# LoRA-A and the gate loaded second, W in four pieces, and new head lists in an eight-core macaron block

## What was changed

LoRA-A and the gate come in one transfer right behind tile 0's rows and are rounded in two pieces (0 and 1). W comes in four pieces of 128 input columns (2 to 5) ahead of and behind the rows of tile 1, with a semaphore for each of the 13 pieces, and places in the staging buffers fixed by a table. TensorE multiplies W of tiles 0 and 1 piece by piece. The norms of tiles 0 to 2 move from ScalarE to VectorE. The heads of all lists are new; from tile 4's T1 on the TensorE list is as before. Lists of the tail are only wrapped otherwise and are left out here.

```diff
--- before.py
+++ after.py
@@ -52,11 +52,20 @@
 
 
 HALF = KT * D // 2
-PIECE_END = [KT * AG, KT * AG + HALF, O_B, O_K] + [O_K + (i + 1) * HALF for i in range((RES - O_K) // HALF)]
+
+
+PIECE_END = [HALF // D * AG, KT * AG] + [KT * AG + (kt + 1) * D for kt in range(KT)] + [O_K]
+PIECE_END += [O_K + (i + 1) * HALF for i in range((RES - O_K) // HALF)]
 PIECE = [(a, b) for a, b in zip([0] + PIECE_END, PIECE_END)]
-STAGING = 4
-
-DVE_PIECES = (0, 1, 5, 7, len(PIECE) - 1)
+W_PIECE, B_PIECE = 2, 2 + KT
+K_PIECE, V_PIECE, Q_PIECE = (B_PIECE + 1 + 2 * i for i in range(3))
+
+
+STAGE_AT = [("raw0", 0), ("raw0", PIECE_END[0])] + [("skip", kt * D) for kt in range(KT)] + [("raw1", 0)]
+STAGE_AT += [("raw0", 0), ("raw1", D), ("body", 0), ("body", HALF), ("raw0", 0), ("raw1", D)]
+STAGE_AFTER = {K_PIECE: 1, Q_PIECE: K_PIECE, Q_PIECE + 1: K_PIECE + 1}
+
+DVE_PIECES = (0, 1, 10, 12)
 
 
 
@@ -70,43 +79,43 @@
 
 LOW_WEIGHTS_LAST = {"W": (0, 1), "K": (0,), "V": (0,), "Q": (PRE,)}
 PE_STAGE1 = (
-    "warm:0 warm:1 warm:2 warm:3 warm:4 T1:0 warm:5 warm:6 T1:1 warm:7 warm:8 warm:9 warm:10 warm:11 AGh:0  "
-    "AGl:0 Whha:0 AGh:1 T1:2 AGl:1 Whhb:0 Wlha:0 Wlhb:0 Whla:0 TG:0 Whh:1 Wlh:1 Whlb:0 WBh:0 WBl:0 TG:1  "
-    "Whl:1 WBh:1 WBl:1 Bhh:2 Ahh:2 Bhl:2 T1:3 T2:0 Blh:2 Ahl:2 Alh:2 Bhh:3 Bhl:3 Khha:0 Ahh:3 Ahl:3 Alh:3  "
 ...
+    "warm:0 warm:1 warm:2 warm:3 warm:4 warm:5 warm:6 warm:7 warm:8 T1:0 warm:9 warm:10 warm:11 warm:12 AGh:0 Whh0:0 AGl:0 T1:1 Wlh1:0 "
+    "Whh2:0 Wlh2:0 Whh1:0 Whl0:0 Whh3:0 Wlh3:0 Whh0:1 Whh1:1 Whl0:1 TG:0 AGh:1 AGl:1 Wlh1:1 Whl3:0 Whl1:0 Whl2:0 "
+    "Wlh0:0 Whh3:1 Whl2:1 Whh2:1 Wlh0:1 Whl3:1 Wlh2:1 Wlh3:1 WBh:0 WBl:0 TG:1 T1:2 Whl1:1 WBh:1 Bhh:2 WBl:1 T1:3 "
+    "Ahh:2 Bhl:2 T2:0 Blh:2 Ahl:2 Ahh:3 Alh:2 Bhh:3 Khha:0 Khhb:0 Bhl:3 Klha:0 Ahl:3 TG:2 Alh:3 WBh:2 WBl:2 T1:4 "
+    "Blh:3 Klhb:0 Khla:0 Khlb:0 Vhha:0 Vhhb:0 Vlha:0 Vlhb:0 Ahh:4 Bhh:4 T2:1 Vhla:0 Vhlb:0 Ahl:4 Alh:4 TG:3 Bhl:4 "
 ...
 DVE_STAGE1 = (
-    "st1:0 st1:1 st1:2 T1lo:0 T1lo:1 lo:0 lo:1 choice:0 gating:0 choice:1 TGlo:0 gating:1 st1:3 TGlo:1 x1:0  "
-    "st2:0 T1lo:2 x1:1 st2:1 st1:4 T1lo:3 T2lo:0 choice:2 gating:2 lo:5 TGlo:2 x1:2 st2:2 T1lo:4 lo:7  "
-    "choice:3 gating:3 T2lo:1 choice:4 wv:0 st1:5 TGlo:3 T2lo:2 st1:6 gating:4 x1:3 st2:3 T1lo:5 TGlo:4 wv:1  "
 ...
+    "st1:0 norm1:0 lo:0 st1:1 lo:1 T1lo:0 norm1:1 choice:0 gating:0 T1lo:1 st1:2 choice:1 gating:1 TGlo:0 norm1:2 "
+    "st1:3 x1:0 TGlo:1 T1lo:2 st2:0 x1:1 T2lo:0 T1lo:3 st2:1 choice:2 gating:2 st1:4 TGlo:2 x1:2 lo:10 choice:3 "
+    "st2:2 T1lo:4 gating:3 T2lo:1 choice:4 TGlo:3 wv:0 st1:5 gating:4 T2lo:2 x1:3 st2:3 TGlo:4 T1lo:5 wv:1 x1:4 "
 ...
 ACT_STAGE1 = (
-    "norm1:0 T1hi:0 norm1:1 T1hi:1 hi:0 hi:1 norm1:2 hi:2 ex:0 hi:3 TGhi:0 ex:1 TGhi:1 T1hi:2 hi:4 norm1:3  "
-    "norm2:0 hi:5 T1hi:3 T2hi:0 hi:6 ex:2 norm1:4 norm2:1 TGhi:2 hi:7 T1hi:4 ksq:0 ex:3 norm2:2 T2hi:1 hi:8  "
-    "kexp:0 T2hi:2 ex:4 TGhi:3 norm1:5 ksq:1 kexp:1 TGhi:4 norm2:3 T1hi:5 T2hi:3 norm1:6 ksq:2 norm2:4  "
 ...
+    "hi:0 hi:1 hi:2 T1hi:0 hi:3 hi:4 T1hi:1 hi:5 ex:0 hi:6 ex:1 TGhi:0 TGhi:1 T1hi:2 norm1:3 hi:7 norm2:0 T1hi:3 "
+    "hi:8 T2hi:0 hi:9 ex:2 hi:10 TGhi:2 norm1:4 norm2:1 hi:11 ksq:0 T1hi:4 T2hi:1 ex:3 kexp:0 norm2:2 ex:4 T2hi:2 "
 ...
 POOL_STAGE1 = (
-    "rstd1:0 rstd1:1 rstd1:2 lo:2 bias:0 lo:3 resid1:0 resid1:1 resid1:2 lo:4 resid1:3 lo:6 rstd2:0 rstd1:3  "
-    "rstd2:1 kscale:0 rstd1:4 rstd2:2 accw:0 lo:8 kscale:1 resid1:4 accv:0 accw:1 rstd1:5 rstd1:6 kscale:2  "
 ...
+    "rstd1:0 lo:2 rstd1:1 lo:3 lo:4 lo:5 lo:6 bias:0 resid1:0 rstd1:2 resid1:1 rstd1:3 lo:7 rstd2:0 lo:8 resid1:2 "
+    "lo:9 rstd1:4 lo:11 kscale:0 accw:0 rstd2:1 rstd2:2 resid1:3 kscale:1 accv:0 accw:1 rstd2:3 resid1:4 kscale:2 "
 ...
 SP_STAGE1 = (
-    "x:0 x:1 x:2 piece:0 piece:1 piece:2 gbias:0 piece:3 const:0 bias:0 x:3 piece:4 piece:5 piece:6 x:4  "
-    "piece:7 piece:8 piece:9 x:5 x:6 x:7 rec:0 rec:1")
+    "x:0 lora:0 piece:2 x:1 gbias:0 piece:3 piece:4 piece:5 x:2 piece:6 x:3 bias:0 piece:7 piece:8 piece:9 piece:10 x:4 "
+    "const:0 piece:11 piece:12 x:5 x:6 x:7 rec:0 rec:1")
 ...
@@ -310,25 +319,25 @@
         ):
             S[name] = sem(name)
         x_loaded = [sem(f"x{i}_loaded") for i in range(len(x0))]
-        staged = [sem(f"staged{i}") for i in range(STAGING)]
+        staged = [sem(f"staged{i}") for i in range(len(PIECE))]
         raw_loaded = [sem(f"raw{i}_loaded") for i in range(2)]
         out_stored = sem("out_stored")
-        staging = [raw[0], raw[1], skip_all, body_all]
+        staging = {"raw0": raw[0], "raw1": raw[1], "skip": skip_all, "body": body_all}
 
         def piece_in(part, i):
 
-            if i > 2:
+            if i >= B_PIECE:
                 a, b = PIECE[i]
                 return res[:, part, a:b]
             blocks = res[:, part, 0:O_B].rearrange("p (k c) -> p k c", k=KT)
-            return blocks[:, :, 0:AG] if i == 0 else blocks[:, (i - 1) * KT // 2:i * KT // 2, AG:AGW]
+            if i >= W_PIECE:
+                return blocks[:, i - W_PIECE, AG:AGW]
+            return blocks[:, i * KT // 2:(i + 1) * KT // 2, 0:AG]
 
         def staged_piece(i):
-            a, b = PIECE[i]
-            rows = staging[i % STAGING][:, 0:b - a]
-            if i > 2:
-                return rows
-            return rows.rearrange("p (k c) -> p k c", k=KT if i == 0 else KT // 2)
+            (a, b), (name, at) = PIECE[i], STAGE_AT[i]
+            rows = staging[name][:, at:at + b - a]
+            return rows if i >= W_PIECE else rows.rearrange("p (k c) -> p k c", k=KT // 2)
 
         def apart(eng):
 
@@ -416,11 +425,13 @@
             sp.dma_start(x0[n % len(x0)][:, :], x[n * P:(n + 1) * P, :]).then_inc(x_loaded[n % len(x0)], 16)
 
         def sp_piece(sp, i):
-            if i >= STAGING:
-                sp.wait_ge(S["res_hi_ready"], i - STAGING + 1)
-                piece_lo_wait(sp, i - STAGING)
-            a, b = PIECE[i]
-            sp.dma_start(staging[i % STAGING][:, 0:b - a], resident[:, a:b]).then_inc(staged[i % STAGING], 16)
+            if i in STAGE_AFTER:
+                sp.wait_ge(S["res_hi_ready"], STAGE_AFTER[i] + 1)
+                for earlier in range(STAGE_AFTER[i] + 1):
+                    if i == K_PIECE or earlier == STAGE_AFTER[i]:
+                        piece_lo_wait(sp, earlier)
+            (a, b), (name, at) = PIECE[i], STAGE_AT[i]
+            sp.dma_start(staging[name][:, at:at + b - a], resident[:, a:b]).then_inc(staged[i], 16)
 
         def sp_record(sp, f):
             if f < 2:
@@ -436,6 +447,8 @@
         def sp_stage1(sp, name, n):
             if name == "x":
                 sp_x(sp, n)
+            elif name == "lora":
+                sp.dma_start(raw[0][:, 0:KT * AG], resident[:, 0:KT * AG]).then_inc(staged[1], 16)
             elif name == "piece":
                 sp_piece(sp, n)
             elif name == "rec":
@@ -496,6 +509,9 @@
             b, hi = ag_bank(k, n), xt(k, n)[0]
             pe.wait_ge(S[f"xt_hi{SET[k]}"], n + 1)
             for kt in range(KT):
+                if n == 0 and kt % 2 == 0:
+                    pe.wait_ge(S["res_hi_ready"], kt // 2 + 1)
+                    piece_lo_wait(pe, kt // 2)
                 w, cols = ag_cols(kt)
                 pe.matmul(b[:, 0:2 * AG].rearrange("p (h a) -> p h a", h=2), hi[:, cols], res[:, :, w],
                           start=kt == 0, stop=False)
@@ -546,6 +562,12 @@
                 if m > 0:
                     pe.wait_ge(S["eq_ready"], m)
 
+        def pe_weight_wait(pe, kind, piece):
+            if kind == "hl":
+                piece_lo_wait(pe, piece)
+            else:
+                pe.wait_ge(S["res_hi_ready"], piece + 1)
+
         def pe_stage1(pe, name, n):
             m = n - PRE
             if name == "warm":
@@ -558,9 +580,6 @@
                     pe.wait_ge(S["ident_ready"], 2)
                 pe_transpose_norm(pe, 1, n)
             elif name == "AGh":
-                if n == 0:
-                    pe.wait_ge(S["res_hi_ready"], 1)
-                    piece_lo_wait(pe, 0)
                 pe_lora_a_hi(pe, 1, n)
             elif name == "AGl":
                 pe_lora_a_lo(pe, 1, n)
@@ -579,15 +598,14 @@
                     last.then_inc(S["ag_done1"], 1)
             elif name[0] in "WKVQ" and name[1:3] in KIND:
                 matrix, kind, half = name[0], name[1:3], name[3:]
-                kts = {"": range(KT), "a": range(KT // 2), "b": range(KT // 2, KT)}[half]
+                kts = {"": range(KT), "a": range(KT // 2), "b": range(KT // 2, KT),
+                       **{str(kt): range(kt, kt + 1) for kt in range(KT)}}[half]
                 if kind == "hh" and half in ("", "a"):
                     pe_bank_free(pe, matrix, n)
-                if n == 0 or n == PRE and matrix == "Q":
-                    piece = {"W": 1, "K": 4, "V": 6, "Q": 8}[matrix] + (half == "b")
-                    if kind == "hh":
-                        pe.wait_ge(S["res_hi_ready"], piece + 1)
-                    elif kind == "hl":
```

(26 more changed lines are left out.)

## The computation

```python
def _layernorm(x):                       # eps 1e-5, no scale, no shift
    return (x - mean(x)) / sqrt(var(x) + 1e-5)

def ffn(x):                              # W 512x512, eight LoRA experts of rank 16, top 2 by the gate
    base = x @ W.T + b
    gates, idx = softmax_of_top2(x @ gate_w.T + gate_b)
    xA = einsum('nd,erd->ner', x, lora_A)
    delta = einsum('ner,eor->neo', xA, lora_B)
    return base + sum_over_top2(delta[idx] * gates)

def attn(x):                             # _rms is x * rsqrt(mean(x*x) + 1.19e-7)
    q, k, v = split(_rms(x) @ w_qkv.T, 3)
    w = exp(_rms(k))
    y = sigmoid(_rms(q)) * cumsum(w * v, 1) / (cumsum(w, 1) + 1e-6)
    u, g = split(y @ w_swiglu.T, 2)
    return x + (u * silu(g)) @ w_out.T

x = x + 0.5 * ffn(_layernorm(x))         # x: (4, 1024, 512) float32
x = x + attn(_layernorm(x))
x = x + 0.5 * ffn(_layernorm(x))
```

## The kernel as it stood

| what | us |
|---|---|
| time, median of 3 executions | 272.66 (272.65 to 272.68) |
| span of the profiled execution, slowest core | 271.1 (all cores: 270.0 to 271.1) |
| PE busy | 266.9 (98%), 1393 matmul records |
| PEld busy | 227.5 (84%) |
| DVE, ACT, POOL busy | 169.0 (62%), 110.4 (41%), 86.7 (32%) |
| granted TensorE clock, every core | 1.000 |
| chain that ended last | PE 98%, all else 0% |

### Profiler output for the unedited kernel

One profiled execution on the slowest core, in us unless ns is written; L12 is line 12 of the kernel. 1 busy time (PEld: TensorE's weight loads), 2 busy tenths in 40 slices (PEclk: granted clock), 3 DMA queues, 4 the chain that ended last, 5 costly groups with the idle time before them and its releaser, 6 DMA issues.

```text
span 271.1 us, 4134 instructions; the slowest of 8 cores (270.0 to 271.1 us)
## 1 busy us (share of the span) xinstructions
PE 266.9 (98%) x1393; PEld 227.5 (84%) x1393; DVE 169.0 (62%) x404; ACT 110.4 (41%) x207; POOL 86.7 (32%) x161
## 2 busy tenths in 40 slices
PE   8999999999999999999999999999999999999996
PEld 7979998888888988899888888888888888888885
DVE  3678687562878878978733553435544553378973
ACT  2737564452456565566532343332442441112110
POOL 4299879686654564600000000000000000018300
DMA  6987411006001100303333312334222300000003
GB/s 161 272 230 159 145 49 40 0 2 231 2 2 52 64 2 1 117 2 115 118 116 118 116 23 96 116 116 116 58 68 109 116 2 0 1 0 2 0 39 116
DMA packets 6067, 20.98 MB, mean 77 GB/s; under 512 B 928, under 2 KB 1184, under 8 KB 6048
## 3 DMA queue, kind: packets, MB, share of 16 engines
q1 hardware_dynamic: 6048, 20.73, 24.9%
HBM read 19.68 MB, written 1.05 MB: 76 GB/s over the span
## 4 chain that ended last, share of the span: by engine, by line
PE 98%; issue 0%; ACT 0%; POOL 0%; DVE 0%; POOLq 0%
PE bank_pair L476 16%; PE side_b L476 8%; PE bank_u L476 8%; PE bank_pair L685 4%; PE bank_pair L688 4%; PE bank_pair L686 4%; PE bank_g L456 3%; PE bank_pair L456 3%; PE bank_u L456 3%; PE bank_pair L458 3%; PE side_b L458 3%; PE side_b L456 3%; PE bank_u L458 3%; PE bank_g L458 3%; PE bank_pair L457 3%; PE bank_u L457 3%
## 5 line engine op out<-in xcount | busy, mean ns | idle before, releaser
L1314 POOL TENSOR_TENSOR skip<-skip,half_bias 128x512 f32<-128x512 f32 x4 | 5.1, 1291 | 126.8 <-DVE body_tok L956 126.8
L476 PE MATMUL bank_pair<-res,xt_hi 128*128 128x512 f32 (+2 forms) x160 | 35.1, 352 | 0.0
L476 PEld LDWEIGHTS bank_pair<-res,xt_hi 128*128 128x128 f32 x160 | 26.1, 188 | 3.1 <-DVE x L1084 0.5
L933 DVE TENSOR_TENSOR res<-raw,res 128x512 fp32r<-128x512 f32 (+2 forms) x34 | 24.0, 734 | 1.7 <-ACT res L787 1.7
L787 ACT ACTIVATE res<-raw 128x512 fp32r<-128x512 f32 (+2 forms) x36 | 23.4, 683 | 0.0
L1157 DVE SCALAR_TENSOR_TENSOR hid<-hid,bank_pair 128x512 f32<-128x512 f32 x8 | 5.5, 688 | 22.3 <-ACT hid L911 22.2
L476 PE MATMUL bank_pair<-res,xt_lo 128*128 128x512 f32 (+2 forms) x80 | 18.3, 350 | 0.0
L787 ACT ACTIVATE h_hi<-hid 128x512 fp32r<-128x512 f32 x12 | 7.6, 634 | 24.5 <-DVE hid L1163 24.5
L476 PE MATMUL side_b<-res,xt_hi 128*128 128x512 f32 x64 | 17.3, 400 | 0.0
L476 PE MATMUL bank_u<-res,xt_hi 128*128 128x512 f32 x64 | 17.3, 400 | 0.0
L1157 DVE SCALAR_TENSOR_TENSOR hid<-hid,bank_g 128x512 f32<-128x512 f32 x8 | 5.5, 687 | 18.5 <-ACT hid L911 18.4
(11 more groups left out here) (330 smaller groups left out, 744.1 us busy)
## 6 DMA issues: line engine op xcount, KB each, us to landing
raw<-stream SPq DMA_DIRECT2D x16, 768.0 KB, 5.1
raw<-resident SPq DMA_DIRECT2D x5, 512.0 KB, 5.0
x<-x_rows SPq DMA_DIRECT2D x8, 256.0 KB, 3.6
skip<-resident SPq DMA_DIRECT2D x2, 512.0 KB, 6.9
out_rows<-skip SPq DMA_DIRECT2D x3, 256.0 KB, 2.1
body_tok<-resident SPq DMA_DIRECT2D x1, 512.0 KB, 5.3
raw<-resident SPq DMA_DIRECT2D x1, 272.0 KB, 6.2
body_tok<-resident SPq DMA_DIRECT2D x1, 256.0 KB, 9.4
```

What stands on the lines that cost most here:

```text
L476: last = pe.matmul(acc, part[:, kt * P:(kt + 1) * P], res[:, weight, o + kt * step:o + kt * step + width], start=kind == "hh" and kt == 0, ...
L933: dve.tensor_tensor(lo, src, f32(hi), ALU.subtract).then_inc(S[ready], 1)
```

## A guess before measuring

The prediction took TensorE to bound the kernel and summed +0.15 (start and T1:1) - 0.3 (W in pieces) + 0.2 (tight spots) = +0.05 us, so about 272.7 us, no change (within 0.2%: 0.53); range 272.0 to 273.6.

## Measured

Slower: a run takes 0.65% more time than it did.

| what | before | after |
|---|---|---|
| time, median | 272.67 us (272.65 to 272.71) | 274.36 us (274.27 to 274.68) |
| ratio of times | 1 | 1.0065, 95% interval 1.0051 to 1.0079 |
| span of the slowest core, profiled execution | 271.1 | 272.2 |
| span, median of the eight cores | 270.45 | 271.55 |

The change made the kernel slower by 1.7 us. The profiled execution after took 274.68 us by itself. Two executions of the kernel before, 303.3 and 307.0 us with the cores of one die at granted clocks of 0.82 to 0.94, are left out of all that follows.

What follows compares the result with a forecast made beforehand.

Steps and rivals of the forecast that it cites:

- TensorE bounds the kernel: Whole kernel: TensorE is busy 98% of the span; only the first useful matmul's start and standstills behind it change the time.
- The start comes 0.25 us sooner: Ahead of AGh:0: a gap of about 0.2 us goes, AGh:0 starts at about 10.8 us instead of 11.03.
- even 10 to be out of reach: At the start: faster by over 0.5 us needs a start near 10 us, which thirteen warm words don't allow; faster 0.17.
- T1:1 costs about 0.4 us behind the start: Behind AGh:0: T1:1's issue, about 0.4 us, is now paid there; net with the sooner start about +0.15 us.
- W in four pieces saves 0.3 us of standstill: Behind the start: weight loads stood still 0.7 us, some 0.3 not hidden; multiplying W pieces as they land saves -0.3 us.
- New tight spots cost +0.2 us together: Behind the start: fourth W block behind T1hi:1, T1lo:1 behind gating:0, tile 0's second-norm statistics behind T1lo:2; together +0.2 us.
- From K on nothing changes: From K on: the list is as good as the same, and TensorE did not wait there before.
- The strongest way to slower: VectorE chain of tiles 0 and 1 falls behind, each link adding a stall: together 0.8 us, 273.5 us; slower 0.30.

Runs made afterwards that it cites:

- the best variant: The changed kernel with tile 1 ahead of the start again, plus tile 6's statistics ahead of x1:4 and its norm ahead of kexp:2: 273.62 us.

## Looking back

### Why the prediction was wrong

**The main cause.** With the new lists TensorE comes to several words before ScalarE and VectorE have their operands ready, and stands still there: from the first useful product to the first V products of tile 0 it took 24.11 us instead of 22.56 (median of the cores), 1.55 us more, and 0.26 us more ahead of the transposition of tile 6. Of the 1.55, 0.4 us is the transposition of tile 1 (T1:1), now paid behind the start. The rest is nearly all standstill: the weight loads waited 0.48 us for the fourth W block, 0.22 for the first gated rows and 0.78 for x1:0, VectorE's addition of tile 0's FFN product to its rows. Part of that was hidden by matmuls already loaded; by the starts of the matmuls, held against the pace of the same shapes further down the list (0.23 us for 512 columns), TensorE lost about 0.3 us at the W block and 0.6 at x1:0, and in all 1.1 us more than before. The waits end with ScalarE and then VectorE, whose list from tile 1's low part to x1:0 fills 14.5 to 21.0 us without free time, save a pause of 0.46 us that has no cause in the trace. Against this stands the sooner start: 0.95 us in the median of the cores (10.79 to 9.84 us), but only 0.61 on the latest of them (11.03 to 10.42), and the slowest core sets the time.

Tested: with the fourth W block rounded one word sooner the kernel took 273.83 us instead of 274.36, and the slowest span fell from 272.2 to 271.8. With tile 6's statistics and norm sooner the time fell by 0.6 us in one kernel (274.98 to 274.34) and by 0.25 in another (273.87 to 273.62), the slowest spans by 0.45 and 0.3. The largest wait, that for x1:0, was not removed in any kernel that gained by it.

**The steps.**

- *TensorE bounds the kernel, so only the start and standstills count.* As a frame this held: the sooner start, T1:1 and the standstills make up what the spans lost. But the standstills of the kernel after were sized by single places, and they come from one chain that has no TensorE work between 12.2 and 21.0 us.
- *The start comes 0.25 us sooner, at 10.8, as thirteen warm words hold it there.* The mechanism held, the size did not: 10.35 us on the slowest core, 9.84 in the median. The prediction read one core. The gap that the new list closes was 0.19 us there and 0.31 to 0.40 on the other seven. After the same 36 records the first transposition started between 6.80 and 8.28 us on the eight cores, so four cores started below 9.6 us, where the prediction held even 10 to be out of reach. It helped them (a start 1.30 us sooner reached the V products 1.31 us sooner), but the latest core, at 10.42, sets the time.
- *T1:1 costs about 0.4 us behind the start.* Right: 0.38 us between its row and the next, 11.57 to 11.95.
- *W in four pieces saves 0.3 us of standstill.* Not seen. Neither of the two waits behind this term was for W: 0.36 us stood ahead of the first LoRA-B product, on the slowest core alone of the eight, and 0.3 was for x1.
- *New tight spots cost +0.2 us together.* **This term failed.** The weight loads waited 0.48 + 0.22 + 0.78 us in the head and 0.40 at tile 6, of which 1.1 and about 0.3 us reached the matmuls. The prediction named two of the places, the fourth W block (estimated 13.5 us against TensorE's 13.3; it was 13.39 against 12.9) and T1lo:1 behind gating:0. It missed x1:0: the new list does nearly all W products of tiles 0 and 1 ahead of WBl:0, and then has little work left for TensorE until Bhh:2, which needs x1:0 and T1hi:2, and both wait for WBl:0. (WBl:0 is the last product of tile 0's first FFN, Bhh:2 the first W product of tile 2, T1hi:2 the rounding of tile 2's transposed rows.) From the start of WBl:0 to that of Bhh:2 both kernels took 1.97 us (18.86 to 20.83 before, 19.03 to 21.01 after, rounded), but before TensorE's matmuls filled it, and after they filled 1.5 us and it stood still for 0.5.
- *From K on nothing changes.* Missed by 0.26 us: tile 6's statistics were moved behind x1:4, and T1:6 waited 0.40 us for the norm.
- *The strongest way to slower*, the VectorE chain of tiles 0 and 1 falling behind, each link adding a stall, was in the main what happened, as the terms above show. It was priced at 0.8 us; the profiled executions show 1.1 us on the slowest core (271.1 to 272.2), the times 1.7.

**What stays open.** The best of the nine variants is still 0.9 us above the kernel before, and two that were to close the sum gave back what they took or more: moving x1:0 ahead of one more item, with the fourth W block and the norm of tile 2 mended too, raised the time to 274.98; taking the norm of tile 2 off VectorE on top of the best variant left it at 273.81. So the late fourth W block and tile 6's order are shown as causes, for 0.4 to 0.5 and about 0.3 us. That the rest is the same chain up to x1:0 is argued from the traces, not shown. With tile 1's rows and transposition ahead of the start again the time fell to 273.87, but the slowest span only from 272.2 to 272.1, so that tile 1's place is not shown as a cause in the head. The pieces of W and tile 1's norm on VectorE were in every variant, and undoing them was not tried; nor were the fourth W block, the norm of tile 2 and tile 6 mended together with x1:0 left in its place. Also open: the time less the slowest span was 1.8 to 1.9 us in seven executions of the kernel before and 2.0 to 2.5 in four of the kernel after, some 0.3 us of the 1.7 that no row shows; in the best variant it was 1.8 again.

### What to carry to other kernels

When a head is rearranged so that the engine on the critical path starts sooner, add up the lists of the helpers, from the step that sets them off to the first product that needs their result, and the work that the engine has left meanwhile; what the first sum has more turns into waiting. A sooner start counts as it falls on the latest core, not on the median one. A wait in a trace is one of several that end near each other: ask what would have ended second before moving words. And keep work that needs nobody between the last step of a dependent chain and its consumer; 2.0 us of it hid the end of the chain here, 1.5 us did not.

### What the runs showed of the hardware that was not expected

The moment at which TensorE's matmuls come faster differs from core to core by some 3 us under the same instructions. In the kernel after, core 0 and core 2 run the same 36 records (stretches of TensorE: busy and records, granted clock, DMA share, GB/s), core 0 first:

```profile
4.00:5.00 1.00, 1.00 (x10) 1.00 0.97 103
5.00:6.00 1.00, 1.00 (x11) 1.00 0.94 180
6.00:7.00 1.00, 1.00 (x11) 1.00 0.99 300
```

```profile
4.00:5.00 1.00, 1.00 (x7) 1.00 1.30 125
5.00:6.00 1.00, 1.00 (x7) 1.00 0.42 111
6.00:7.00 1.00, 1.00 (x6) 1.00 1.07 291
7.00:8.00 1.00, 1.00 (x10) 1.00 0.94 237
```

The granted clock reads 1.00 in both, so here only the records per microsecond tell. The first transposition, behind these 36 records, started at 6.80 us on core 0 and at 8.28 on core 2, and their spans were 271.1 and 272.1 us. An eight-core time takes the latest of eight such moments: single cores of the kernel after had spans from 270.9 us on, but the slowest was 272.2 or 272.3 in each of four executions. The Trainium skill, "TensorE: Matmul & The Clock Gate", section "What's actually happening", says that the array runs at 1.2 GHz when it comes from idle and at 2.4 once it has been busy; the pace of these rows agrees with that, the recorded clock does not show it. A standstill of 2.3 us in the middle of the head, on one core of one experiment, was followed by about 3 us at a granted clock of 0.50, the lower level (1.2 GHz), and that core's span was 1.6 us longer than its neighbours' (273.8 against 272.2); behind the standstill of 1.7 us on core 0 the granted clock stayed at 1.00.

The norm on VectorE, a subtraction and scaling (128x512 f32, SBUF to SBUF), took 0.48 us alone and 0.60 to 1.61 us when an addition or subtraction of 1.3 us on GpSimd (128x512 f32) was under way or began within 0.04 us of it. How long depended on what was left of the other: in all 26 such cases of these traces the norm ended 0.28 or 0.29 us after the GpSimd instruction. The Trainium skill, "SBUF — State Buffer", section "SBUF: two separate sides", calls the port pair that the two share an exclusive lock, where "the other fully blocks"; these ends agree with that. The norm on ScalarE took 0.71 to 0.73 us beside such an addition and without one.

Between the statistics of tile 3 and their aggregation VectorE stood still for 0.5 us in the kernel after, on all eight cores, and so in most variants. It belongs to a place in VectorE's sequence rather than to that instruction: it stands ahead of the 60th record of its trace, and in the kernel with only the norm of tile 2 moved to ScalarE, x1:0 was that record, with a pause of 0.45 us ahead of it. The kernel before has none there. In the kernel after the pause lies in the chain that x1:0 ends. Nothing in the trace says why it comes.
